# One block for two stages, a new step order, weights prepared ahead, and idle transposes before either stage

## What was changed

- One Block holds both stages: each engine runs its part of stage A and then its part of stage B. What still keeps them apart are the semaphores `ctrl_ok` (counts are there) and `left_a` (stores and scatters have landed).
- In stage A the engines' orders within a step are new, some operations move to the step before, and the wide sums are made by a `tensor_tensor` maximum of a tile with itself in place of a copy.
- Weights: expert 0's and half of its down part are split in stage A, expert 1's gate and up part at the start of stage B; expert 2's are loaded in stage A. From then on the load of expert e+3 is issued by ScalarE in the first block of e; SyncE loads no weights in stage B.
- Stage B's loop over pairs of experts becomes straight code for 8 experts.
- TensorE transposes the identity 20 times ahead of stage A and 56 times ahead of stage B; no one reads the results.

```diff
+        block = whole.enter_context(nc.Block())
+        def _(sp):
+            first["sync"](sp)
+            second["sync"](sp)
...
 # stage A, sync
         def step(k):
+            if k == 6:
+                load_dn(sp, 1, 1)
+            if k == 12:
+                sp.wait_ge(gu_split, GU_PIECES)
+                load_gu(sp, 2, 0)
+            if k == 16:
+                sp.wait_ge(dn_split, 1 + DN_PIECES)
+                load_dn(sp, 2, 0)
...
+        for r in range(ROWS_RING):
+            sp.wait_ge(rows_st[r], 64 * len(range(r, NP, ROWS_RING)))
+        sp.sem_inc(left_a, 1)
...
 # stage A, gpsimd
-            if 4 <= k and k % 2 == 0 and k // 2 - 2 < GU_PIECES:
+            if k in (4, 6, 8, 10):
                 split_piece(k // 2 - 2)
+            if k in (12, 14):
+                pool.wait_ge(dn_hi, k // 2 - 5)
+                rest_of_piece(pool, dn_piece(0, k // 2 - 6), dn_split)
-        for r in range(ROWS_RING):
-            pool.wait_ge(rows_st[r], 64 * len(range(r, NP, ROWS_RING)))
...
 # stage A, tensor: one step
         def confidence(b):
             pe.wait_ge(x2t_ok, b + 1)
-            pe.wait_ge(t1_ok, min(b + 2, B))
...
         def step(k):
-            if is_row(k):
-                keys(k)
-                values(k)
-            if is_row(k - 1):
-                pe.wait_ge(exp_ok, 2 * k - 1)
-                after(pe, rt_ok, k - 1)
-                weights_turned(k - 1, 0, ps_t0, t0_ps)
-            if is_row(k - 2):
-                pe.wait_ge(xn2_ok, k - 1)
-                after(pe, ez_ok, k - 2)
-                turned(ps_x2t, rows[:, (k - 2) // 2 % ROWS_RING, k % 2, 0, :], x2t_ps)
-            if back_pair(k) is not None:
-                slots(back_pair(k))
             if is_row(k):
...
                 masks(k)
                 pe.wait_ge(xn_ok, k + 1)
                 after(pe, t0_ok, k)
                 turned(ps_xt, xn[:, k % 2, :], xt_ps)
+            if back_pair(k) is not None:
+                slots(back_pair(k))
             if is_row(k - 1):
                 pe.wait_ge(exp_ok, 2 * k)
-                after(pe, x2t_ok, k - 1)
+                after(pe, ez_ok, k - 2)
                 weights_turned(k - 1, 1, ps_t1, t1_ps)
             if is_row(k):
                 queries(k)
+            if is_row(k - 2):
+                pe.wait_ge(xn2_ok, k - 1)
+                pe.wait_ge(t1_ok, min(k, B))
+                after(pe, ez_ok, k - 2)
+                turned(ps_x2t, rows[:, (k - 2) // 2 % ROWS_RING, k % 2, 0, :], x2t_ps)
             if is_row(k - 1):
                 sums_turned(k - 1)
-                attended(k - 1)
             if is_row(k):
                 scores(k)
+            if is_row(k - 1):
+                attended(k - 1)
             if is_row(k - 2):
                 confidence(k - 2)
+            if is_row(k + 1):
+                keys(k + 1)
...
             if is_row(k - 1):
                 attention_out(k - 1)
+            if is_row(k + 1):
+                values(k + 1)
+            if is_row(k):
+                pe.wait_ge(exp_ok, 2 * k + 1)
+                after(pe, rt_ok, k)
+                weights_turned(k, 0, ps_t0, t0_ps)
+
+        for _ in range(20):
+            pe.transpose(ps_xt[:, 0:P], ident[:, :], ident[:, :])
+        keys(0)
+        values(0)
...
 # stage A, vector: one step
-            if is_row(k - 2):
-                norm_2(k - 2)
             back[1]()
             front[0]()
-            if is_row(k):
-                norm_1(k)
+            if is_row(k - 1):
+                sums(k - 1)
             back[0]()
             front[1]()
-            back[2]()
-            if is_row(k - 1):
-                sums(k - 1)
-            front[2]()
-            back[3]()
             if is_row(k - 1):
                 sums_wide(k - 1)
+            back[2]()
+            front[2]()
+            if is_row(k - 2):
+                norm_2(k - 2)
+            back[3]()
             if is_row(k):
                 queries_keys(k)
             front[3]()
             back[4]()
+            if is_row(k):
+                tops(k)
             if is_row(k - 1):
                 attended(k - 1)
             front[4]()
             back[5]()
-            if is_row(k):
-                tops(k)
+            if is_row(k + 1):
+                norm_1(k + 1)
...
 # stage B, tensor
+        pe.wait_ge(ctrl_ok, 1)
+        for _ in range(56):
+            pe.transpose(ps_g[0][:, 0:P], ident[:, :], ident[:, :])
...
 # stage B, scalar (vector and gpsimd follow with their parts of the same pieces)
+        round_gu(1, 1, range(GU_PIECES))
         act.wait_ge(init_ok, 1)
         act.activation(silu[0][:, :], act_s[1][:, :], ACT.Silu).then_inc(silu_ok, 1)
         x_part(0)
-        def body(n, slot, e, j, has_next, in_first):
-            if has_next[0]:
+        def body(n, slot, e, j, in_first):
+            splits = e > 0 and e + 1 < E
+            if splits:
                 with in_first():
                     round_gu(e + 1, 1 - slot, range(GU_PIECES // 2))
...
             y(n)
+            if e + 3 < E:
+                with in_first():
+                    act.wait_ge(gu_split, GU_PIECES * (e + 2))
+                    load_gu(act, e + 3, 1 - slot)
...
 # stage B, gpsimd
+        pool.wait_ge(left_a, 1)
         pool.memset(y_out[:, :], 0.0).then_inc(ids_ok, 1)
```

More of the change, by code:

```diff
@@ L29 @@
 YRING, META = 4, 8
+ROWS_RING, X1_RING, LD_RING = 3, 3, 4
 EPS = 1e-5
@@ L116, in rest_of_piece, with _, early_tiles @@
             eng.tensor_tensor(lo, src, hi.bitcast(F32), ALU.subtract).then_inc(done, 1)
+        ctrl_ok, left_a = sem("ctrl_ok"), sem("left_a")
+        b_ctx = whole
+        x1, rows, pos = (sb(n, shape, dt) for n, shape, dt in (
+            ("x1", [P, X1_RING, DM], F32), ("rows", [P, ROWS_RING, 2, 2, ROW], F32), ("pos", [P, 2, 2, 2], I32)))
         with ExitStack() as a_ctx:
-            phase_a(nc, a_ctx, locals())
-        with ExitStack() as b_ctx:
-            phase_b(nc, b_ctx, locals())
+            first = phase_a(nc, a_ctx, locals())
+        w_hi.append(sb("w_hi1", [P, GU], F32R))
+        w_lo.append(sb("w_lo1", [P, GU], F32R))
+        early = early_tiles(sb)
+        second = phase_b(nc, whole, locals())
+        block = whole.enter_context(nc.Block())
+        @block.sync
+        def _(sp):
+            first["sync"](sp)
+            second["sync"](sp)
+        @block.tensor
+        def _(pe):
+            first["tensor"](pe)
+            second["tensor"](pe)
+        @block.scalar
+        def _(act):
+            first["scalar"](act)
+            second["scalar"](act)
+        @block.vector
+        def _(dve):
+            first["vector"](dve)
+            second["vector"](dve)
+        @block.gpsimd
+        def _(pool):
+            first["gpsimd"](pool)
+            second["gpsimd"](pool)
+def early_tiles(sb):
+    return {
+        "meta": sb("meta", [P, META, 2]),
+        "silu": [sb("silu0", [P, CH])],
+        "act_s": [sb("act_s1", [P, CH])],
+        "a_hi": [sb("a_hi0", [P, KC, P], F32R)],
+        "a_lo": [sb("a_lo0", [P, KC, P], F32R)],
+    }
 def phase_a(nc, a_ctx, g):
@@ L127, in phase_a @@
     pad, pad_in = g["pad"], g["pad_in"]
-    load_gu, load_dn, gu_piece, round_piece, rest_of_piece, gu_ld, gu_hi, gu_split, dn_split, w_dn = (g[n] for n in (
-        "load_gu", "load_dn", "gu_piece", "round_piece", "rest_of_piece", "gu_ld", "gu_hi", "gu_split", "dn_split",
-        "w_dn"))
+    load_gu, load_dn, gu_piece, dn_piece, round_piece, rest_of_piece = (g[n] for n in (
+        "load_gu", "load_dn", "gu_piece", "dn_piece", "round_piece", "rest_of_piece"))
+    gu_ld, dn_ld, gu_hi, gu_split, dn_hi, dn_split, w_dn = (g[n] for n in (
+        "gu_ld", "dn_ld", "gu_hi", "gu_split", "dn_hi", "dn_split", "w_dn"))
     def sb(name, shape, dt=F32):
@@ L136, in ps @@
         return a_ctx.enter_context(nc.psum_tensor(name, shape, dt))
-    def sem(name):
-        return a_ctx.enter_context(nc.semaphore(name))
+    sem = g["sem"]
+    ctrl_ok, left_a = g["ctrl_ok"], g["left_a"]
     NP = B // 2
     HALF = H // 2
-    ROWS_RING, X1_RING, LD_RING = 3, 3, 4
+    x1, rows, pos = g["x1"], g["rows"], g["pos"]
     ltri = sb("ltri", [P, P], BF16)
@@ L217, in phase_a @@
     (norm2, var2, pow2_ok, xn2_ok, x2t_ps, x2t_ok, z_ps, ez_ok, choice, best_ok, gap_ok, oh_ok, ratio_ok, slot_ps,
-     slot_ok, weigh, token_ok, pos_ok, counts_ps, ctrl_ok, dve_end) = (sem(n) for n in (
+     slot_ok, weigh, token_ok, pos_ok, counts_ps, dve_end) = (sem(n) for n in (
         "norm2", "var2", "pow2_ok", "xn2_ok", "x2t_ps", "x2t_ok", "z_ps", "ez_ok", "choice", "best_ok", "gap_ok",
-        "oh_ok", "ratio_ok", "slot_ps", "slot_ok", "weigh", "token_ok", "pos_ok", "counts_ps", "ctrl_ok", "dve_end"))
+        "oh_ok", "ratio_ok", "slot_ps", "slot_ok", "weigh", "token_ok", "pos_ok", "counts_ps", "dve_end"))
     N_CONST = 3
@@ L239, in phase_a, with sync @@
     STEPS = range(0, B + 4)
-    block = a_ctx.enter_context(nc.Block())
-    @block.sync
-    def _(sp):
```

(155 more changed lines are left out.)

14 lines of the change are left out of this document (5 added, 9 removed).

## What the kernel has to compute

```python
x = x + tanh(g_xattn[0]) * attention(layernorm(x), ctx, ctx, mask, Wq, bq, Wk, bk, Wv, bv, Wo, bo)
h = layernorm(x)
bids = sigmoid(h @ conf_w.T + conf_b) * wealth
top_bids, chosen = top_k(bids, 2)                  # 8 experts
combine = sum(one_hot(chosen, 8) * softmax(top_bids)[..., None], axis=2)
expert_out[e] = (silu(h @ gate_w[e].T) * (h @ up_w[e].T)) @ down_w[e].T      # inner width 1024
x = x + tanh(g_ffn[0]) * einsum('ebsh,bse->bsh', expert_out, combine)
```

## Where the time went without the edit

| | before |
|---|---|
| median of 3 runs | 579.4 us (578.62 to 581.31) |
| the profiled execution's own time | 577.27 us |
| its span | 575.5 us |
| granted TensorE clock, mean | 0.969 |
| TensorE busy | 506.7 us (88%) |
| VectorE, ScalarE, GpSimd busy | 290.3, 250.7, 209.2 us |
| moved by DMA | 49.86 MB, mean 87 GB/s |

### One profiled run, no edit

The page is one execution under the profiler, slowest core; times in us unless marked ns, Lnnn a source line. Parts: engine busy times, 40 slices in busy tenths (PEclk is TensorE's granted clock), DMA queues, the critical chain, the costliest instruction groups (busy, mean ns, idle before and its releaser), DMA issues.

```text
span 575.5 us, 12038 instructions
## 1 busy us (share of the span) xinstructions
PE 506.7 (88%) x3223; PEld 416.4 (72%) x3224; DVE 290.3 (50%) x708; ACT 250.7 (44%) x660; POOL 209.2 (36%) x238
## 2 busy tenths in 40 slices
PE   4898989889720999899999999998999999999992
PEld 3677767677510777778888888887788888888871
DVE  1657778777651685863333333349533333333330
ACT  1557576665701684753232323248523232323230
POOL 5313454644253385671212121217741212121212
PEclk9999999999975899999999999999999999999997
DMA  8742122211123897651112121264311111111111
GB/s 269 253 153 69 66 75 67 83 56 38 38 82 77 317 319 244 216 145 27 27 27 27 27 27 27 27 192 113 79 29 27 29 28 28 27 28 31 27 21 18
DMA packets 27003, 49.86 MB, mean 87 GB/s; under 512 B 3296, under 2 KB 23904, under 8 KB 24928
## 3 DMA queue, kind: packets, MB, share of 16 engines
q1 hardware_dynamic: 17968, 32.18, 16.9%
q0 software_dynamic: 7296, 9.47, 9.9%
q10 hardware_dynamic: 1712, 7.88, 4.2%
HBM read 36.76 MB, written 12.75 MB: 86 GB/s over the span
## 4 chain that ended last, share of the span: by engine, by line
PE 61%; issue 2%; DVE 1%; DMA 1%; ACT 1%; POOL 0%; DVEq 0%; SPq 0%; POOLq 0%; ACTq 0%
PE ps_g L1033 19%; PE ps_u L1033 19%; PE ps_y L1049 11%; PE ps_t L1039 5%; PE ps_y L1048 5%; PE ps_x L1023 1%; PE ps_y L1051 1%; DMA out<-y_out,ids 1%; DVE meta L1179 1%; DVE x_lo L1181 1%; ACT x_hi L1107 1%; DMA xb<-expert_rows 0%; POOL out L1235 0%; POOL y_out L1251 0%; DVEq L1099 0%
## 5 line engine op out<-in xcount | busy, mean ns | idle before, releaser
L1186 DVE TENSOR_TENSOR act_s<-silu,ps_u 128x512 f32<-128x512 f32 x76 | 52.1, 686 | 177.4 <-ACT silu L1111 177.4
L1111 ACT ACTIVATE silu<-ps_g 128x512 f32<-128x512 f32 x76 | 45.4, 597 | 191.1 <-PE ps_u L1033 191.1
L1049 PE MATMUL ps_y<-w_dn,a_hi 128*128 (+1 forms) x312 | 117.3, 404 | 1.0 <-DVE y_ring L1197 1.0
L1250 POOL CAST ids<-meta 128x1 int32 x39 | 10.2, 261 | 201.1 <-DVE y_ring L1197 191.6
L1048 PE MATMUL ps_y<-w_dn,a_lo 128*128 (+1 forms) x273 | 79.6, 292 | 0.0
L1235 POOL DMA_INDIRECT out<-y_out,ids x40 | 64.3, 1608 | 30.7 <-POOL y_out L1251 30.4
L1033 PE MATMUL ps_g<-w_hi,x_hi 128*128 128x512 f32 x152 | 62.2, 409 | 8.0 <-DVE x_lo L1181 8.0
L1049 PEld LDWEIGHTS ps_y<-w_dn,a_hi 128*128 128x128 f32 x312 | 58.8, 189 | 9.7 <-DVE y_ring L1197 1.2
L1033 PE MATMUL ps_g<-w_hi,x_lo 128*128 128x512 f32 x152 | 61.0, 401 | 0.0
L1033 PE MATMUL ps_u<-w_hi,x_hi 128*128 128x512 f32 x152 | 61.0, 401 | 0.0
L1033 PE MATMUL ps_u<-w_lo,x_hi 128*128 128x512 f32 x152 | 60.5, 398 | 0.0
(11 more groups left out here) (155 smaller groups left out, 911.9 us busy)
## 6 DMA issues: line engine op xcount, KB each, us to landing
raw<-in_w_experts SPq DMA_DIRECT2D x8, 2048.0 KB, 8.7
raw<-in_w_experts ACTq DMA_DIRECT2D x7, 1024.0 KB, 5.2
xb<-expert_rows SPq DMA_DIRECT2D x39, 129.0 KB, 2.1
x_all<-in_x SPq DMA_DIRECT2D x16, 128.0 KB, 2.6
out<-x SPq DMA_DIRECT2D x16, 128.0 KB, 1.7
ctx_s<-in_ctx_t SPq DMA_DIRECT2D x15, 128.0 KB, 2.1
expert_rows<-pad_rows SPq DMA_DIRECT2D x8, 129.0 KB, 3.0
mask_s<-in_mask SPq DMA_DIRECT2D x8, 128.0 KB, 2.2
```

The lines of the kernel that those rows point to most:

```text
L1049: ins = pe.matmul(ps_y2[:, :], a_hi[c][:, n, :], w, start=(k == 0), stop=(k == KI - 1))
L1111: act.activation(silu[c][:, :], ps_g[c][:, :], ACT.Silu).then_inc(silu_ok, 1)
L1186: dve.tensor_tensor(act_s[c][:, :], silu[c][:, :], ps_u[c][:, :], ALU.mult).then_inc(act_ok, 1)
L1250: pool.tensor_copy(ids[:, :], meta[:, bass.ds(at(), 1), 1:2].rearrange("p a b -> p (a b)")).then_inc(ids_ok, 1)
```

## On the chip

Faster: a run takes 0.55% less time than it did.

| | before | changed |
|---|---|---|
| median | 578.62 us (11 runs on the same chips) | 574.82 us (11 runs, 573.25 to 577.38) |
| ratio | | 0.9945, 95% interval 0.9929 to 0.9961 |
| profiled execution, its span | 577.27 us, 575.5 us | 573.25 us, 571.5 us |

The account below looks back on a forecast made before the run. The prediction took TensorE, busy 88% of the span, as the bound, with only idle time and slow clock to win: 579.4 - 8 - 1.5 - 8 - 2.5 = 559.4, say 560 us, range 550 to 571.

Parts of the forecast that it names:

- the sum's 20 us: Whole kernel: gains of 8 (attention stage), 1.5 (start), 8 (between the stages) and 2.5 us (expert stage), taken from 579.4.
- Attention stage, 8 us forecast: Attention steps: TensorE's 15.5 us wait for normed rows goes, part comes back as other waits; gain 8 us.
- such a return: Attention steps: part of the removed wait comes back as waits for the queries/keys tile or for the exponents.
- a ring of dependent work: Each attention step: exponents, masks, transpose, queries, scores, maxima, exponents stay a dependent cycle that leaves little slack.
- Start, 1.5 us: Kernel start: weights arrive late in any order; a warmed clock makes the slow first matmuls faster; gain 1.5 us.
- 3 us for the block's end that goes: Between the stages: without the block's end, the first expert rows load sooner after the last scatter; about 3 us saved.
- 2 for slots: Between the stages: the slots no longer queue behind the row transposes; 2 us more saved.
- The clock, 3 us: Between the stages: idle transposes hold up the clock, granted at 0.50 from 170 to 189 us; gain 3 us.
- Expert stage, 2.5 us from x_lo waits: Expert stage: earlier weights and no weight load ahead of a SyncE row load take 2.5 of 8.0 us of waits.
- The strongest way to the other side: Attention steps: scores wait about 1.5 us per step for VectorE's queries/keys tile, 24 us back, 583 us; slower by over 0.5%: 0.04.

## Looking back

### Why the prediction was wrong

The forecast was 560 us (550 to 571): 8 us gained in the attention stage, 1.5 at the start, 8 between the stages, 2.5 in the expert stage. The direction was right; the time came out at 574.8 us, against 578.6 for the kernel before. The main cause of so small a gain is the attention stage: the 15 steps from the first scores to the last took 134.49 us, against 134.75 before, because TensorE's own work and two short waits already fill a step (8.73 us against 8.93), and because VectorE stalls beside GpSimd's subtractions (4.1 us in all, 2.6 before) took most of the rest. By the two profiled executions the sum's 20 us fell short by 7.3 us in the attention stage, by 4.8 in the clock and the expert stage together, by 1.3 between the stages, and by 2.5 at the end of the kernel, a place that the sum did not have.

**Attention stage, 8 us forecast, 0.3 measured in the steps and 0.4 at the stage's end: the step that failed.** The forecast had the transposes' wait for the normed rows go and half of it come back elsewhere. The wait did go (15.5 us to 3.4). Two things ate up the gain: the first left 1.8 us of the 8, and the second took 1.5 of these.

- TensorE's own work leaves little to gain. A plain step had 0.93 us of waiting in 8.93 before; in the new order it has two waits, 0.35 us for the queries/keys tile and 0.28 us for the transposed weights, and lasts 8.73. Each answers to something that TensorE has just produced, so I read them as coming back in every step; no run took one of them away. I had allowed for such a return and sized it at half. The waits of a plain step came back to two thirds (0.63 of 0.93 us), and the step itself became only 0.20 us shorter. My reason for it was wrong too: a ring of dependent work through exponents, transposes, queries, scores and maxima. With the maxima made 0.53 us shorter in every step, plain steps still lasted 8.73 us, so no ring through the maxima sets them. Without the long steps the 15 distances would be 132.2 us before (134.75 less 2.6) and 130.4 after: the new order was worth 1.8 us there.
- GpSimd's subtractions of weights stall VectorE. This I had not seen, though it is in the trace of before: four VectorE copies of 2.0 to 2.1 us, each beside a subtraction of 2.35 us, made four steps 0.65 us longer. The change moved expert 0's down weights into this stage, all of them (two pieces of 1024 columns) and not half, as the list of changes above has it, which makes six subtractions in place of four, and five of them hit something: four times an addition of 8 columns, stretched from 0.15 us to between 1.9 and 2.2 us, directly ahead of the maxima, and once the widened sums, 2.12 us. At the sixth the addition had begun 0.04 us ahead of the subtraction and took its usual 0.15 us. The five steps cost 4.1 us (9.37 + 9.65 + 9.42 + 9.42 + 9.89 less five times 8.73), against 2.6 before. With the six subtractions replaced by plain writes all steps lasted 8.73 us, their sum fell to 130.41, and the kernel took 569.70 us in place of 574.82.

The change had replaced the stalled copy by a `tensor_tensor` of a tile with itself, and that was hit too. This line of the changed kernel, beside its subtraction, shows it:

```profile
144.90 2.34 POOL L117 TENSOR_TENSOR w_dn<-raw,w_dn 128x1024 fp32r<-128x1024 f32 x1
145.40 2.12 DVE L735 TENSOR_TENSOR rinv_w<-rinv 128x256 f32<-128x256 f32 x1
```

The Trainium skill, on the page "SBUF — State Buffer" under "Who interferes with whom", has the rule for both: a VectorE instruction with two SBUF inputs contends with a GpSimd instruction that reads SBUF, not with one that only writes it, and a copy can contend through its two-port mode. The traces agree: beside a subtraction a copy took 2.00 us, and `tensor_tensor` 2.12 and 2.21 us; within a write, `tensor_tensor` took 0.15 us.

**Start, 1.5 us: held.** The first scores began at 14.30 us in place of 15.77. The first keys' products took 1.06 us in place of 2.05, and the first values' products, which had to wait for their weights in both kernels, 1.13 us in place of 2.08. No run left out the 20 idle transposes, so that they are the cause is read from the traces.

**Between the stages, 3 us for the block's end that goes and 2 for slots (the rows' places in the experts' regions) worked out sooner: 3.7 came, but a good part was only moved.** The stretch from the last attention product to the first gate product shrank by 3.7 us. The load of the first rows followed the last scatter by 5.2 us in place of 7.8 (2.6 of the 3 forecast), and the last scatter followed the last attention product by 13.3 us in place of 14.1 (0.8 of the 2 forecast). Part of the block's end was GpSimd's drain of 2.69 us. It did not vanish: the drain at the end of the kernel grew from 3.33 to 5.96 us, and the end of the kernel by 2.5 us. The sum took the drain for gained, and nothing in it looked at the other end. With a drain of 2.69 us put back between the stages, where nothing waits for it, the last one fell to 3.33 us and the kernel took 571.58 us in place of 574.82.

**The clock, 3 us: too large.** By the profiled executions the 56 idle transposes are worth 1.3 us: without them the span was 572.8 us in place of 571.5. By the medians it is 0.3 us (575.11 against 574.82), with intervals that overlap. They brought the clock to 1.00 at 174.3 us, but behind them TensorE was idle for 1.4 us until the rows came and for 1.3 us more until x_lo was there, and from 181.1 to 184.5 the clock was granted at 0.50, over the first gate products. In all four profiled kernels that have these transposes and both gaps it fell at or close to the first gate products. With both gaps filled by further transposes, and the signal that frees the load moved ahead of them, the clock stayed at 1.00 and the expert stage took 375.3 us in place of 377.1. The Trainium skill, "TensorE: Matmul & The Clock Gate", section "HAM oscillation — how this bites in real kernels", describes a kernel whose waits for data between stretches of matmuls let the clock drop, so that each next stretch starts at the low one. The traces agree in part: behind the two gaps the new stretch still began at 1.00 and fell to 0.50 0.4 us later, and with the gaps filled it did not fall.

**Expert stage, 2.5 us from x_lo waits: failed.** The forecast took these waits of TensorE for the low part of the expert rows (x_lo) to come from late weights and from weight loads ahead of row loads. They are 8.0 us in the changed kernel as before. The traces show another cause, the stall of the attention stage again: 6.7 of the 8.0 us are six waits, and in each the VectorE copy of two columns just ahead of x_lo took 0.96 to 1.76 us, in place of 0.16, because it began within GpSimd's subtraction of down weights and ended only behind it. The kernel before has seven such copies (0.82 to 1.74 us), behind seven of its eight waits. The change left these subtractions beside these copies. No run took them away, so what their removal would give is not shown. The stage gained 0.7 us; without the idle transposes it took 378.25 us, more than the 377.77 of before, so the new order of the weights shows no gain in it.

**The strongest way to the other side, scores waiting 1.5 us per step for the queries/keys tile:** this wait came, but at 0.35 us in a plain step and 5.8 us in all.

### What to carry to other kernels

Before counting a wait of the busiest engine as a gain, look for which operations it will wait for next: where its own work is 8.0 us of an 8.93 us step, a new order can win 0.9 at most, and won 0.2. Look through an engine's operations for single ones that last many times their usual time, above all just ahead of what the busiest engine waits for, and for what another engine did at that moment; moving more such work into a stage costs more than its busy time says. And a cost at a block's end, such as a drain behind indirect DMAs, belongs where an engine is idle: taking the block's end away only sends it to the next one. A signal that others wait for belongs ahead of filler work.

### What the runs showed of the hardware

- A drain of GpSimd took 83 to 84 ns for each indirect DMA since its last drain, in all cases seen: 2.69 us behind 32, 3.33 us behind 40, 5.96 us behind 72. All of them had landed by then.
- An addition of 128x8 bf16 took 2.21 us where it began 0.16 us after the start of a GpSimd subtraction of 2.35 us, 0.15 us where it began 0.04 us before one, and 0.15 us within a GpSimd write of 0.95 us.
- A stalled VectorE operation as small as these ended with the subtraction: the addition, and six copies of 128x2 f32 in the expert stage (0.96 to 1.76 us in place of 0.16), ended 0.02 to 0.03 us behind it.
- The clock went to 0.50 within the first half microsecond of new work (181.1 us) while it had read 1.00 through the 2.7 us of near idleness ahead of it. So a granted clock of 1.00 at the moment when work resumes does not mean that it stays.
